# A graph-network and expert kernel: the column chunks of each half strip in ascending order, and the row-sum matmul moved behind the older products in the first six strips

**Trace summary.** How to read it: one execution, slowest core, us unless ns; L and a number is a source line. 1 busy time by engine, 2 the same in 40 slices (tenths; PEclk the granted TensorE clock), 3 DMA queues, 4 the chain that set the end, 5 groups by cost and what they waited for, 6 DMA issues and landing times.

```text
span 1218.8 us, 14627 instructions
## 1 busy us (share of the span) xinstructions
PE 1081.0 (89%) x4726; PEld 810.8 (67%) x4726; DVE 712.6 (58%) x1164; ACT 688.4 (56%) x2220; POOL 172.3 (14%) x270
## 2 busy tenths in 40 slices
PE   0226587999999999999999999999999979999996
PEld 0115476788888888888888888655555535577555
DVE  4576767777778686675866665344433463333325
ACT  6787879888979787787876666111111102232122
POOL 1000000000000000000000000421000057412474
PEclk9966778999999999999999999999999989999999
DMA  9999999999999898897978774699888849679834
GB/s 377 429 429 427 426 407 418 394 421 392 412 419 361 348 380 339 300 350 285 357 293 337 270 307 174 225 357 343 308 276 279 271 139 341 203 229 282 302 93 152
DMA packets 74092, 391.49 MB, mean 321 GB/s; under 512 B 9288, under 2 KB 29984, under 8 KB 57632
## 3 DMA queue, kind: packets, MB, share of 16 engines
q1 hardware_dynamic: 55680, 358.94, 76.9%
q0 software_dynamic: 9536, 27.32, 6.5%
q10 hardware_dynamic: 8800, 4.30, 1.2%
HBM read 372.70 MB, written 17.83 MB: 320 GB/s over the span
## 4 chain that ended last, share of the span: by engine, by line
PE 70%; DMA 14%; ACT 11%; DVE 3%; issue 2%; SPq 0%; POOL 0%; DVEq 0%; ACTq 0%
PE bank L894 37%; PE bank L909 20%; DMA raw<-in_adj 13%; ACT discard L581 10%; PE bank L1043 2%; PE bank L1027 2%; PE bank L1012 2%; PE bank L1001 2%; PE bank L942 1%; PE bank L956 1%; DMA turned<-in_adj_t 1%; PE bank L991 1%; PE bank L950 1%; ACT root L568 1%; PE bank L917 0%
## 5 line engine op out<-in xcount | busy, mean ns | idle before, releaser
L581 ACT ACTIVATE discard<-raw 128x512 bf16<-128x512 f32 x920 | 564.7, 616 | 37.6 <-DMA raw<-in_adj 36.3
L894 PE MATMUL bank<-turned,g 128*128 128x256 f32 x2120 | 491.2, 388 | 8.0 <-DVE turned L701 7.3
L894 PEld LDWEIGHTS bank<-turned,g 128*128 128x128 f32 x2120 | 410.5, 195 | 67.1 <-DVE turned L701 8.9
L701 DVE STREAM_TRANSPOSE turned<-raw 128x1024 f32<-128x1024 f32 x265 | 308.0, 1211 | 42.8 <-DMA raw<-in_adj 39.6
L909 PE MATMUL bank<-turned,g 128*128 128x512 f32 x608 | 280.6, 604 | 8.7 <-DMA turned<-in_adj_t 7.9
L909 PEld LDWEIGHTS bank<-turned,g 128*128 128x128 f32 x608 | 110.5, 192 | 122.9 <-issue 111.9
L581 ACT ACTIVATION_READ_ACCUMULATOR discard<-raw 128x1 f32 x920 | 172.4, 187 | 0.0
L894 PE MATMUL bank<-prod,g 128*128 128x256 f32 x464 | 113.2, 388 | 3.1 <-DVE prod L701 3.1
L463 POOL TENSOR_TENSOR pairs<-part 128x16 f32<-128x16 f32 x32 | 6.7, 211 | 675.1 <-ACT discard L581 675.1
L894 PEld LDWEIGHTS bank<-prod,g 128*128 128x128 f32 x464 | 89.6, 195 | 17.4 <-DVE prod L701 4.7
L728 DVE TENSOR_REDUCE part<-raw 128x3 f32<-128x1536 f32 (+2 forms) x42 | 61.7, 1469 | 48.9 <-DMA raw<-in_adj 48.9
(11 more groups left out here) (123 smaller groups left out, 730.1 us busy)
## 6 DMA issues: line engine op xcount, KB each, us to landing
raw<-in_adj SPq DMA_DIRECT2D x128, 2048.0 KB, 9.8
turned<-in_adj_t SPq DMA_DIRECT2D x152, 512.0 KB, 5.1
xs<-in_x POOLq DMA_DIRECT2D x32, 256.0 KB, 5.8
raw<-in_pack SPq DMA_DIRECT2D x80, 80.5 KB, 3.1
y_rows<-raw POOLq DMA_DIRECT2D x20, 256.0 KB, 7.2
z_rows<-raw POOLq DMA_DIRECT2D x20, 256.0 KB, 5.3
raw<-y_rows ACTq DMA_DIRECT2D x16, 256.0 KB, 4.1
out<-prod SPq DMA_DIRECT2D x12, 256.0 KB, 2.8
```

The lines of the kernel that those rows point to most:

```text
L581: nc.scalar.activation(discard[:, k % 2, :], raw[:, n % RAW, i, :], ACT.Copy, accum_out=part[:, s % 2, u, i, q:q + 1])\
L701: nc.vector.transpose(dst, src[:, :, :, p[2] % TQ, :]).then_inc(piece_turned, 1)
L894: ins = nc.tensor.matmul(bank[:, HROWS * u:HROWS * u + HROWS], g[:, t, b, :], slot(p)[:, b, :], start=(b == groups[0] and i in opens), sto ...
```

**Starting point.**

| what | value |
|---|---|
| time, median of 3 runs | 1219.14 us (1217.31 to 1222.16) |
| the profiled execution: time, span | 1220.72 us, 1218.8 us |
| TensorE matmul busy (PE) | 1081.0 us, 89% of the span |
| VectorE (DVE), ScalarE (ACT), GpSimd (POOL) busy | 712.6, 688.4, 172.3 us |
| chain that ended last | PE 70%, DMA 14%, ACT 11%, DVE 3%, issue 2% |
| bytes moved | 391.49 MB, mean 321 GB/s |

**Task.**

```python
def setup_inputs(seed=0):          # x: (8192, 128) f32, adj: (8192, 8192) f32, all weights f32
    ...

def gnn(H, A, W):
    d_inv_sqrt = jnp.sum(A, axis=1) ** (-0.5)
    A_norm = d_inv_sqrt[:, None] * A * d_inv_sqrt[None, :]
    return jax.nn.relu(A_norm @ H @ W)

def ffn(xf, router_w, router_b, W1, b1, W2, b2):      # 32 experts, hidden size 32
    idx = jnp.argmax(xf @ router_w.T + router_b, axis=-1)
    h = jax.nn.relu(jnp.einsum('nd,ndh->nh', xf, W1[idx]) + b1[idx])
    return jax.nn.relu(jnp.einsum('nh,nhd->nd', h, W2[idx]) + b2[idx])

def reference(x, adj, ...):
    x = x + gnn(layernorm(x), adj, gnn_W)
    return x + ffn(layernorm(x), ...)
```

**Patch.** The four chunks of a half strip are read from the first columns to the last instead of from the last to the first, and the left products follow in the same order. `sum_quads`, which stood two pieces before the end of the left products in every strip, now stands behind all of them in strips 0 to 5 and four pieces before their end from strip 6 on. Strip 0 keeps the pieces of one column tile less, so that two pieces more are read in the second phase. A piece of the first phase may take only a slot whose last reader stands ahead of the `sum_quads` of the piece's own half strip. The actions that hung on a chunk's number (square root of the sums, layer norm of the next strip, saving a finished strip) follow the new order.

```diff
-    KEEP = [5] + [4] * 4 + [3] * 4 + [2] * 7
+    KEEP = [4] * 5 + [3] * 4 + [2] * 7
...
-    LATE = 2
+    LATE = [0] * 6 + [4] * (STRIPS - 6)
...
-    chunks1 = [(s, u, q) for s in range(STRIPS) for u in range(2) for q in reversed(range(QS))]
+    chunks1 = [(s, u, q) for s in range(STRIPS) for u in range(2) for q in range(QS)]
...
-    left = {(s, u): [((s, u, t), (0, 1)) for q in reversed(range(QS)) for t in range(TQ * q, TQ * q + TQ) if t < s]
+    left = {(s, u): [((s, u, t), (0, 1)) for t in range(s)]
             for s in range(STRIPS) for u in range(2)}
...
     for s, u in halves:
-        if u == 0:
-            before[s] = n + max(0, len(left[s, u]) - LATE)
+        before[s, u] = n + max(0, len(left[s, u]) - LATE[s])
         n += len(left[s, u]) + len(column[s, u])
...
-    slots += [("g", s, before[s]) for s in range(0, STRIPS, 2)]
+    slots += [("g", s, before[s, 0]) for s in range(0, STRIPS, 2)]
...
-        free = [k for k in slots if place[p] < k[2] and (place[p] < N1 or k[1] < SLOTS2)]
+        if i < len(turned_order) - len(phase2):
+            free = [k for k in slots if place[p] < k[2] and last[k] < before[p[0], p[1]]]
+        else:
+            free = [k for k in slots if place[p] < k[2] and k[1] < SLOTS2]
...
-                n = chunks1.index((s, u, 0))
+                n = chunks1.index((s, u, QS - 1))
...
-                if q == QS - 1 and s >= 2:
+                if q == 0 and s >= 2:
...
-                    if i == 0 and n and q == QS - 1:
+                    if i == 0 and n and q == 0:
                         sums_root_(*chunks1[n - 1][0:2])
...
-                if u == 1 and q == 2 and s + 1 < STRIPS:
+                if u == 1 and q == 1 and s + 1 < STRIPS:
                     norm_root_(s + 1)
...
-                    if (u, q) == ((0, 1) if r + BANKS1 == s else (1, QS - 1)):
+                    if (u, q) == ((0, 1) if r + BANKS1 == s else (0, 2)):
                         save(r)
...
-                if n and q == QS - 1:
+                if n and q == 0:
                     finish_sums(*chunks1[n - 1][0:2])
...
-                    if k == max(0, len(left[s, u]) - LATE):
+                    if k == max(0, len(left[s, u]) - LATE[s]):
                         sum_quads(s, u)
                     multiply_1(i)
                     i += 1
-                if not left[s, u]:
+                if min(LATE[s], len(left[s, u])) == 0:
                     sum_quads(s, u)
```

**Estimate beforehand.** Transfers bound the kernel to about 260 us, TensorE from 300 us. Lead gains 2.4, minus 4.6, plus 3.7, about 1.5 us left, against 3.7 us more in the second phase: about 2 us slower, forecast 1220.5 us, range 1212 to 1231.

**Outcome.** Change in run time: +0.47%.

The changed kernel takes 1225.37 us (median of 5 runs, 1224.33 to 1228.40) against 1220.05 us for the kernel before in the same rounds: a ratio of 1.0047, 95% interval 1.0026 to 1.0068, so it is slower by some 5 us. The profiled execution of the changed kernel took 1228.40 us, the longest of its five, that of before 1220.72 us, so the traces lie some 2 us further apart than the medians.

The account below looks back on a forecast made before the run.

Parts of the forecast that it names:

- The step on the order of the chunks: Strip 4's second half: left pieces made while the rest lands, so column products start about 2.4 us earlier.
- the ten waits for the sums: First phase: TensorE's ten waits for the sums taken for the ten half strips of strips 0 to 4.
- The step on strip 5: Strip 5: the sum's chain, about 2.3 us, has no product to hide it in two half strips, minus 4.6.
- The step on the kept pieces: Strip 5 loses two kept pieces, plus 3.7 us of lead; they return in the second phase, 3.7 us more.
- The step on strip 6 and later: From strip 6 on: sum two pieces earlier, pieces turned 3.7 us sooner, slots scarce; 1 us stalls would give 1235 us.
- the risk: From strip 6 on: a 1 us stall in each half strip, slots scarce, would give 1235 us; slower had chance 0.25.
- The faster way that the prediction named: Strips 3 to 5 denser, clock granted in full earlier, most idle time after 180 us goes: 1211 us; faster 0.17.

**Why the prediction was right on the time and wrong on the step.**

**The main cause.** The sums' matmul is the small matmul that finishes the row sums of a half strip; the left pieces are the older products, which need none of these sums. In the changed kernel the loss comes from the place of the sums' matmul from strip 6 on, four left pieces before their end instead of two. With only that part of the move in the changed kernel (two pieces before the end in strips 0 to 5) the time is 0.30% above the kernel before (0.19 to 0.40%); with only the other part (behind all left products in strips 0 to 5, two before the end later) it is 0.00% (-0.14 to +0.13%); with the old place everywhere -0.03% (-0.16 to +0.11%). The whole change is +0.47% (0.26 to 0.68%). Whether the place in the first six strips adds to the loss when the other is there too is left open: the intervals of 0.30 and 0.47% overlap. All this holds for the new order of the chunks. In the old order the new place alone costs 0.62% (0.38 to 0.85%) in another way: at strip 6's first half TensorE waits 1.69 us with the clock at 1.00, but the sums of strip 5 are already 7 us late.

**How it costs.** Strip 6's first half is the last place where TensorE of the changed kernel catches up with the transfers; its trace shows no further wait up to the second phase, in which the pieces that were not kept are read again. The half strip has six left pieces. Four of them used to stand ahead of the sums' matmul, now two. When the sums are not there TensorE stands at the matmul, although four left pieces are queued behind it that do not need them: in the trace it makes none of them first. The trace of the changed kernel (start, length, engine, line, what, idle time before it):

```profile
259.96 5.41 PE L897 MATMUL bank<-turned,g 128*128 128x256 f32 x16 [3.02 <-DVE g L712]
...
278.38 0.60 PE L920 MATMUL bank<-part_q,quads 128*128 128x8 f32 x2 [3.52 <-POOL part_q L469]
278.83 13.97 PE L897 MATMUL bank<-turned,g 128*128 128x256 f32 x52
292.64 1.03 PE L897 MATMUL bank<-g 128*128 128x256 f32 x4
```

In the kernel before, the same matmul came at nearly the same time, without any wait, with twice as many left products made ahead of it:

```profile
271.87 1.97 PE L894 MATMUL bank<-turned,g 128*128 128x256 f32 x8 [0.65 <-ACT prod L563]
273.68 1.89 PE L894 MATMUL bank<-g 128*128 128x256 f32 x8
275.40 3.62 PE L894 MATMUL bank<-turned,g 128*128 128x256 f32 x16
278.86 0.28 PE L917 MATMUL bank<-part_q,quads 128*128 128x8 f32 x2
```

The wait costs a second time. Behind the 3.52 us of idleness the granted clock is at half, 1.2 GHz instead of 2.4, as the stretches of the changed kernel show:

```profile
279.00:283.00 4.00, 4.00 (x10) 0.50 1.01 422
283.00:287.00 4.00, 4.00 (x18) 0.89 1.06 408
287.00:291.00 4.00, 4.00 (x20) 1.00 0.91 365
```

The Trainium skill, page "TensorE: Matmul & The Clock Gate", Part 1, says that the array's clock is gated to half after idleness and that activity releases it; the trace agrees, with 0.50 right behind the wait and 1.00 from 287 us on.

The 52 records behind the wait take 13.8 us to the next line's start; at 0.218 us each, the pace with the old place at full clock, 11.4. So 3.5 us of waiting and 2.4 us of clock, about 6 us, are lost in one half strip, and from there to the second phase TensorE is full, so nothing gives them back: that phase starts at 780.8 us, against 774.1 us with the old place everywhere, 6.7 us later. The two ratios, 0.47% for the whole change and -0.03% with the old place everywhere, are about 6 us apart as well.

Two things stay open. With the new place from strip 6 on alone the trace shows the same wait and the same half clock (3.19 us, 0.50), while the ratios, 0.30 and -0.03%, are 4 us apart; the missing 2 us are not explained. The sums of strip 6's first half also came later in both traces (at 278.1 and 277.4 us) than with the old place everywhere (275.1 us). That delay is a part of the wait, and its cause is open. With the new place in strips 0 to 5 alone they came as late as 279.1 us, and with four left pieces ahead TensorE waited only 0.48 us for them.

**The step on the order of the chunks**, a lead of 2.4 us at strip 4's second half because the older products no longer wait for the last chunk: about half of it appears (the column products, those with the half strip's own rows, begin at 217.4 us, before at 218.7 us) and none of it lasts. With the new order, the new kept pieces and the old place of the sums' matmul the kernel takes 0.9997 of the time before, and with the new kept pieces alone 1.0002. The older products are made earlier, and TensorE then waits for the sums of strip 5: 1.69 and 3.26 us in that run. The transfers still bound the kernel there. The prediction had also taken the ten waits for the sums in the kernel before for those of strips 0 to 4. The trace has eight in strips 0 to 3, none in strip 4, and two in strip 5, of 0.61 and 0.62 us: TensorE was already level with the sums in strip 4.

**The step on strip 5**, minus 4.6 us for a chain of the sums with nothing to hide it: the 2.3 us for one chain, for which the prediction gave no source, were well sized, 1.43 and 3.02 us in the changed kernel, but they are not lost. Without the exposed chain TensorE idles as long there, for the sums (1.69 and 3.26 us); with the chain exposed in strips 0 to 5 alone the time stays as before. The mistake was to let TensorE become the limit in strip 5 rather than in strip 6.

**The step on the kept pieces**, 3.7 us out of strip 5 and 3.7 us into the second phase: right in size. Done alone in the kernel before, the first phase ended 3.1 us earlier, the second took 3.6 us longer, and the time is 1.0002 (0.9989 to 1.0014). Putting the pieces back in the changed kernel left it at 1.0039, as slow as it was.

**The step on strip 6 and later**, which the sum held at zero and the risk at a stall of 1 us in each half strip for want of slots: this is the term that failed. There was one stall, not twenty, in one half strip. It came from the last chunk's sums, not from slots (between 220 and 300 us VectorE waited only 0.8 us for TensorE to give a slot free), and with the clock behind it it was worth about 6 us. So the forecast of 1220.5 us lies 4.9 us below the 1225.37 measured: the right direction and within the range, but by luck, since the loss of strip 5 that gave the direction was not there, and the loss of strip 6 that was there stood in the sum at nothing. The faster way that the prediction named, a clock granted in full earlier in strips 3 and 4, did not come: it was 0.81 and 0.93 from 140 to 180 and from 180 to 220 us, against 0.79 and 0.91.

**What to carry to other kernels.**

In an engine that takes its work in the order of the queue, as TensorE did with these products, a small instruction that waits for late data belongs as far behind the independent work as the work that depends on it allows, and the place to examine first is where the engine passes from being fed by transfers to being the limit: before that point idle time is free, after it data is early, at it each microsecond stays. Count what stands ahead of the waiting instruction there, piece by piece, for that one stage. To a wait of some microseconds on TensorE add the slower products behind it, which here were two thirds as dear as the wait itself.

**What the runs showed of the hardware.**

Of two pauses in the same trace one took the clock down and one did not. Both came right behind an eight-column matmul. In the changed kernel TensorE idled 1.43 us ahead of 239.83 us and kept a clock of 1.00; it idled 3.02 us ahead of 259.96 us and came back at 0.50.

```profile
240.00:244.00 4.00, 4.00 (x19) 1.00 0.90 385
...
260.00:262.00 2.00, 2.00 (x5) 0.50 1.00 426
```
